# State-space preparation in single-tile pieces over four feed-forward groups, with a buffer of its own for normalised rows

## The chip, the cores and the metric

The kernel runs on one core of a Trainium2 chip. The time is device microseconds of one execution, median of several runs. Its engines are TensorE (PE), VectorE (DVE), ScalarE (ACT), GpSimd (POOL) and the DMA queue of SyncE (SP). Each engine takes its instructions in program order; a wait on a semaphore holds everything behind it on that engine.

## The reference, cut to what matters

The input is 8 sequences of 1024 rows of 128 numbers, float32. Four residual stages follow one another:

```python
x = x + attn_a(layernorm(x))   # attention
x = x + ffn(layernorm(x))      # first feed-forward pass
x = x + attn_b(layernorm(x))   # state-space stage
x = x + ffn(layernorm(x))      # second pass, same weights
```

```python
# ffn: one shared and eight routed experts, two of them weighted by a gate
out = sum(cw[:, e] * (silu(x @ w1a[e]) * (x @ w1b[e])) @ w2[e] for e in experts)
# attn_b: what the preparation below belongs to
zxbcdt = x @ W_in.T
dt = softplus(zxbcdt[..., -4:] + dt_bias);  decay = exp(-dt * exp(A_log))
xBC = silu(causal_conv4(zxbcdt[..., 256:768]) + conv_b)   # xs, Bm, Cm
# then a scan over 1024 rows, a gate, a norm and W_out
```

## The kernel before

A tile is 128 rows; there are 64 (NT), 8 for each sequence (T). The feed-forward stage takes 4 tiles at a time (G4), a group; a pass has 16 groups (NG), called 0 to 15 here. A group has nine slots, p = 0 to 8 (NX), one for each expert. In a slot TensorE runs `e_hidden` for the expert three slots ahead (six matmuls of 512 columns, in three-product float32r form, mm3 at L286) and `e_output` for the expert of the slot (three more). Around it ACT takes Silu of the first half (`e_silu`, three ahead), VectorE multiplies and weighs (`e_multiply`, `e_weigh`, three ahead), ACT rounds the result to its high half (`e_high`, one ahead), POOL subtracts to make the low half (`e_low`, one ahead). Two sets of hidden banks in PSUM alternate, so `e_hidden` waits for the Silu and the weighing of two experts before.

In the same slots the next groups' rows are made: at p = 0 VectorE takes the statistics of the group after next (`e_rows`), at p = 1 POOL raises the variance to the power -1/2 (`e_power`), at p = 2 ACT normalises four tiles in one piece (`e_rows`, L622) into `fxn`, at p = 3 TensorE transposes them, and VectorE steps through the gate of the next group in small instructions (`chain`, `next_chain` in `e_group`). The last group but one has no group after next, the last has no next.

On each engine `e_group` has a hook: `beside(n_after, p)`, called in each slot after the slot's `e_hidden` on TensorE, after `e_silu` on ACT, after `e_weigh` on VectorE, after `e_low` on POOL. In the first pass the last two groups, 14 (n_after 1) and 15 (n_after 0), are called with `m_first`, which prepares sequence 0 of the state-space stage in these places. The other groups after the first two run in a hardware loop of two groups an iteration (Fori). What sets the order of the work is thus written out by hand.

The preparation goes in two halves of four tiles (HT) for each of the first two sequences, b = 0 and 1:

- VectorE `m_norm_half` (L1319): four statistics, four aggregations, the variance plus epsilon `ve`; POOL `m_rows_power` (L356) makes `rstd`; VectorE `m_norm_half_3` (L1331) makes `nmean`; ACT `m_rows_norm` (L545) normalises four tiles into `xn` (L550).
- For b = 0 only: TensorE `m_rows_t2` (L905) transposes four tiles; ACT `m_rows_both` (L553) copies them to `xT2`; TensorE `m_project` (L935) makes B or C rows in PSUM bank 7 and `m_steps` (L915) the four time steps of each row; VectorE `m_softplus` (L1339) turns these into `dtv` and `av` in 17 small steps around one ACT exponential (`m_softplus_exp`); TensorE `m_sums` (L923) sums `av`; ACT `m_decays` (L567) takes two exponentials, `dec` and `ea`; TensorE `m_decay_t` turns `ea`, ACT `m_decay_rows` copies it to `dT`, and SP writes it to DRAM and broadcasts it back for the scan.
- The convolution: ACT `m_last_tap` (L579), three VectorE taps (`m_tap`, L1378), ACT `m_conv_silu`.

Before, VectorE's `m_first` puts `m_norm_half(0, p)` in slots 0 and 1 of group 14 and `m_norm_half(1, p - 4)` in slots 4 and 5; ACT's puts the four-tile normalisations in slots 1, 2, 6 and 7; the projection and the steps are in slot 7. In group 15 stand softplus (slots 1 to 3), taps (0 to 2 and 5 to 7), sums (4), exponentials (5) and decay rows (6). `fxn`, the feed-forward stage's normalised rows, is the first half of `xn`, so `m_first` on VectorE waits for the last feed-forward transposes (`f_tr`) before it touches `xn`.

Of the kernel before, what the change touches and what calls it, by code (L numbers as in the profile page):

```python
# [13 lines left out]
def hybrid_block_kernel(nc: bass.Bass, Q: bass.AP, rot_w: bass.AP, scale: bass.AP, bias: bass.AP,  # L14
# [15 lines left out]
    B, S, D = Q.shape  # L30
    P = 128
# [5 lines left out]
    G4 = 4  # L37
# [13 lines left out]
    with ctx:  # L51
# [153 lines left out]
        cwB = part(0, [2, NE, GT])  # L205
        fxn = xn[:, 0:G4, :]
        fxf = xTf[:, 0:GT]
# [147 lines left out]
        def _(pool):  # L355
# [6 lines left out]

            def m_first(n_after, p):
                if (n_after, p) in ((1, 0), (1, 1)):
                    m_rows_power(0, p)
                if (n_after, p) in ((1, 4), (1, 5)):
                    m_rows_power(1, p - 4)

# [24 lines left out]
            def e_group(g, par, n_after, beside=None):  # L393

                for p in range(NX):
                    if p + 1 < NX or n_after > 0:
                        e_low(g, p, par)
                    if beside is not None:
                        beside(n_after, p)
                    if p == 4 and n_after > 0:  # L400
                        e_shares_lo(g + 1)
                    if p == 1 and n_after > 1:
                        e_power(g + 2)
                    if p == 6 and n_after > 1:
                        e_rows_lo(g + 2, par)
# [138 lines left out]
        def _(act):  # L544
            def m_rows_norm(b, hf):  # L545
# [52 lines left out]

            def m_first(n_after, p):
                if n_after == 1:  # L600
                    if p in (1, 2):
                        m_rows_norm(0, p - 1)
                    if p in (4, 5):
                        m_rows_both(0, p - 4, 0)
                    if p in (6, 7):
                        m_rows_norm(1, p - 6)
                    if p == 8:
                        m_last_tap(0, 0, 0)
                else:
                    if p == 0:  # L610
                        m_softplus_exp(0)
                    if p == 3:
                        m_conv_silu(0, 0, 0)
                        m_last_tap(0, 0, 1)
                    if p == 5:
                        m_decays(0, 0)
                    if p == 6:
                        m_decay_rows(0)
                    if p == 8:
                        m_conv_silu(0, 0, 1)  # L620

# [58 lines left out]
            def e_group(k, g, par, first, n_after, beside=None):  # L680
                for p in range(NX):
# [16 lines left out]
                    if beside is not None:  # L698
                        beside(n_after, p)
                if n_after == 0:  # L700
# [99 lines left out]
            def experts(k):  # L800
# [12 lines left out]
                e_group(k, g0 + 1, 1, False, 2)  # L813
                with act.Fori(1, NG // 2 - 1) as i:
                    e_group(k, g0 + 2 * i, 0, False, 2)
                    e_group(k, g0 + 2 * i + 1, 1, False, 2)
                e_group(k, g0 + NG - 2, 0, False, 1, m_first if k == 0 else None)
                e_group(k, g0 + NG - 1, 1, False, 0, m_first if k == 0 else None)

# [84 lines left out]
        def _(pe):  # L904
# [41 lines left out]

            def m_first(n_after, p):
                if n_after == 1:
                    if p == 3:
                        pe.wait_ge(s["f_xh"], NG)  # L950
                        pe.wait_ge(s["m_pad"], 4)
                        m_rows_t2(0, 0)
                    if p == 5:
                        m_rows_t2(0, 1)
                    if p == 7:
                        pe.wait_ge(s["f_cw"], NG)
                        m_project(0, 0, 0, 0)
                        m_steps(0, 0)
                else:
                    if p == 4:  # L960
                        m_project(0, 0, 1, 0)
                        m_sums(0, 0)
                    if p == 6:
                        m_decay_t(0)

# [55 lines left out]
            def e_group(g, par, first, n_after, beside=None):  # L1021
                for p in range(NX):
                    if p + 3 < NX or n_after > 0:
                        e_hidden(g, p, par)
                    if beside is not None:
                        beside(n_after, p)
                    if p == 1 and not first:
# [141 lines left out]
            def experts(k):  # L1169
# [15 lines left out]
                e_group(g0 + 1, 1, False, 2)  # L1185
                with pe.Fori(1, NG // 2 - 1) as i:
                    e_group(g0 + 2 * i, 0, False, 2)
                    e_group(g0 + 2 * i + 1, 1, False, 2)
                e_group(g0 + NG - 2, 0, False, 1, m_first if k == 0 else None)
                e_group(g0 + NG - 1, 1, False, 0, m_first if k == 0 else None)  # L1190

# [126 lines left out]
        def _(dve):  # L1318
            def m_norm_half(b, hf):  # L1319
                q = b * 2 + hf  # L1320
                h = slice(hf * HT, (hf + 1) * HT)
                for t in range(hf * HT, (hf + 1) * HT):
                    dve.bn_stats(stats[:, t, :], X[:, b * T + t, :]).then_inc(s["m_bn"], 1)
# [5 lines left out]
                dve.tensor_scalar(ve[:, h], mv[:, h, 1], EPS, None, ALU.add).then_inc(s["m_ve"], 1)  # L1329

            def m_norm_half_3(b, hf):  # L1331
# [58 lines left out]

            def m_first(n_after, p):
                if n_after == 1:
                    if p == 0:
                        for par in range(2):
                            dve.memset(xT2[:, par, 0:PADW], 0.0).then_inc(s["m_pad"], 1)
                        dve.wait_ge(s["f_tr"], NG)
                        dve.memset(xn[:, :, 0:1], 1.0).then_inc(s["m_pad"], 1)
                        dve.memset(dT[:, 0:1], 0.0).then_inc(s["m_pad"], 1)
                    if p in (0, 1):
                        m_norm_half(0, p)  # L1400
                    if p in (1, 2):
                        m_norm_half_3(0, p - 1)
                    if p in (4, 5):
                        m_norm_half(1, p - 4)
                    if p in (5, 6):
                        m_norm_half_3(1, p - 5)
                    if p == 8:
                        m_softplus(0, 0, 0, 2)
                else:
                    if p in (0, 1, 2):  # L1410
                        m_tap(0, 0, 0, p)
                    if p in (1, 2, 3):
                        m_softplus(0, 0, 5 * p - 3, 5 * p + 2)
                    if p in (5, 6, 7):
                        m_tap(0, 0, 1, p - 5)

# [117 lines left out]
            def e_group(k, g, par, first, n_after, turn, beside=None):  # L1534
# [14 lines left out]
                for p in range(NX):  # L1549
# [16 lines left out]
                    if beside is not None:  # L1566
                        beside(n_after, p)
                    if p == 0 and n_after > 1:
# [210 lines left out]
            def experts(k):  # L1779
# [17 lines left out]
                e_group(k, g0 + 1, 1, False, 2, 0)  # L1797
                with dve.Fori(1, NG // 2 - 1) as i:
                    e_group(k, g0 + 2 * i, 0, False, 2, i)
                    e_group(k, g0 + 2 * i + 1, 1, False, 2, i)  # L1800
                e_group(k, g0 + NG - 2, 0, False, 1, NG // 2 - 1, m_first if k == 0 else None)
                e_group(k, g0 + NG - 1, 1, False, 0, NG // 2 - 1, m_first if k == 0 else None)

# [148 lines left out]
```

## Time and profile before

| | us |
|---|---|
| median of 3 runs | 1561.36 (1557.55 to 1563.18) |
| the profiled execution | 1556.93 |
| its span, first to last instruction | 1555.1 |
| TensorE busy in the span | 1441.1 (93%) |
| VectorE busy | 1128.7 (73%) |
| ACT busy | 902.7 (58%) |
| POOL busy | 753.1 (48%) |

The attention stage runs to about 345 us of the span, the first feed-forward pass from there to 732.6, the state-space stage to about 1188, the second pass to 1550. Groups begin at the matmul of the bias (L1007): group 12 at 624.60, 13 at 647.94, 14 at 670.90, 15 at 705.35; the state-space stage's first matmul (L1202) starts at 732.62. In the second pass group 14 begins at 1513.62 and group 15 at 1533.67; its last output ends at 1550.31. A busy TensorE is not one at its peak: the ends of matmuls are modelled, and an instruction's time overlaps the next one's. Idle time in the views is put down to the instruction that released the waiting one.

### The profile page before, as it was taken

What the parts mean: (1) busy time and instruction counts of PE and PEld (TensorE: products, weight loads), DVE (VectorE), ACT (ScalarE), POOL (GpSimd) and SP (SyncE); (2) the same over time, 40 slices, a digit from 0 to 9 for tenths busy, and PEclk for the clock granted to TensorE, in tenths of its full rate; (3) what the DMA queues carried; (4) which work ended last, traced back from release to release, by engine and by line L of the source; (5) the groups of instructions that cost most, each with busy time, mean ns of one, the idle gap of its engine ahead of it and who ended that gap; (6) DMA issues with size and microseconds to landing.
All of it is one profiled execution on the core that took longest, in us unless ns stands there. A gap on an engine that the chain in (4) does not pass through costs nothing. (4 is left out here: it accounts for less than half of the span.)

```text
span 1555.1 us, 28557 instructions
## 1 busy us (share of the span) xinstructions
PE 1441.1 (93%) x7836; PEld 1191.1 (77%) x7836; DVE 1128.7 (73%) x3201; ACT 902.7 (58%) x1773; POOL 753.1 (48%) x802
## 2 busy tenths in 40 slices
PE   4999999999999999977999999999998999999998
PEld 4888888887777777765887878788876777777776
DVE  5677776777777777775777776776776777777775
ACT  3555555566666666665455455455445676676665
POOL 1210000126666566653455454544565666666665
PEclk9999999999999999999999999999999999999999
DMA  6000000013132133121011101101102232232232
GB/s 173 4 1 0 0 0 0 0 56 110 56 109 109 55 108 109 57 107 55 8 49 56 41 15 55 55 1 55 56 0 69 103 124 97 89 120 103 87 115 75
DMA packets 42263, 96.44 MB, mean 62 GB/s; under 512 B 4499, under 2 KB 24394, under 8 KB 41162
## 3 DMA queue, kind: packets, MB, share of 16 engines
q1 hardware_dynamic: 37964, 92.95, 17.1%
q10 hardware_dynamic: 4222, 2.60, 0.6%
q8 instruction: 32, 0.52, 0.1%
q14 instruction: 45, 0.37, 0.1%
HBM read 90.68 MB, written 4.85 MB: 61 GB/s over the span
## 5 line engine op out<-in xcount | busy, mean ns | idle before, releaser
L385 POOL TENSOR_TENSOR kl<-AF,kh 128x512 fp32r<-128x512 f32 x288 | 371.6, 1291 | 235.0 <-ACT kh L673 234.9
L1510 DVE SCALAR_TENSOR_TENSOR PS<-PS,b1n,AF 128x512 f32<-128x512 f32 x256 | 193.8, 757 | 122.8 <-ACT AF L664 118.5
L288 PE MATMUL PS<-AR,w1h 128*128 128x512 f32 x576 | 235.5, 409 | 18.7 <-DVE AF L1525 17.8
L664 ACT ACTIVATE AF<-PS,b1n 128x512 f32<-128x512 f32 x288 | 197.5, 686 | 95.0 <-PE PS L290 94.9
L290 PE MATMUL PS<-AR,w1l 128*128 128x512 f32 x576 | 228.4, 396 | 0.0
L289 PE MATMUL PS<-AR,w1h 128*128 128x512 f32 x576 | 228.0, 396 | 0.0
L673 ACT ACTIVATE kh<-AF 128x512 fp32r<-128x512 f32 x288 | 181.3, 629 | 55.8 <-PE PS L290 47.5
L1525 DVE TENSOR_TENSOR AF<-PS,AF 128x512 f32<-128x512 f32 x256 | 176.8, 691 | 10.6
L288 PEld LDWEIGHTS PS<-AR,w1h 128*128 128x128 f32 x576 | 108.7, 189 | 68.0 <-DVE AF L1525 43.3
L1202 PE MATMUL PS<-wt,AF 128*128 128x256 f32 x512 | 134.5, 410 | 0.0
L288 PE MATMUL PS<-kh,w2h 128*128 128x512 f32 x288 | 122.3, 425 | 10.2 <-POOL kl L385 10.1
L290 PEld LDWEIGHTS PS<-AR,w1l 128*128 128x128 f32 x576 | 108.9, 189 | 25.9
L1116 PEld LDWEIGHTS PS<-AF 128*128 128x128 f32 x1024 | 122.8, 192 | 3.9
L289 PEld LDWEIGHTS PS<-AR,w1h 128*128 128x128 f32 x576 | 109.2, 190 | 21.7
L1116 PE MATMUL PS<-AF 128*128 128x128 f32 x1024 | 124.7, 275 | 0.0
L761 ACT ACTIVATE AF<-PS,nbias 128x1024 f32<-128x1024 f32 x64 | 71.4, 1115 | 81.9 <-DVE nbias L1686 81.7
L1682 DVE TENSOR_REDUCE nmx<-PS 128x1 f32<-128x1024 f32 x64 | 78.3, 1224 | 50.5 <-PE PS L290 49.6
L290 PE MATMUL PS<-kh,w2l 128*128 128x512 f32 x288 | 114.0, 396 | 0.0
L289 PE MATMUL PS<-kl,w2h 128*128 128x512 f32 x288 | 113.7, 395 | 0.0
L1202 PEld LDWEIGHTS PS<-wt,AF 128*128 128x128 f32 x512 | 99.9, 205 | 12.7
L626 ACT ACTIVATE xn<-X,fnm,frs 128x128 f32 (+1 forms) x128 | 52.7, 482 | 82.1 <-DVE fnm L1436 82.1
L504 POOL TENSOR_TENSOR xD<-y,xD 128x256 f32<-128x256 f32 x56 | 40.8, 728 | 115.3 <-DVE y L1830 115.3
(274 smaller groups left out, 3123.9 us busy)
## 6 DMA issues: line engine op xcount, KB each, us to landing
AF<-cw_rows SPq DMA_DIRECT2D x128, 512.0 KB, 5.4
AF<-decay_rows SPq DMA_DIRECT2D x8, 2048.0 KB, 7.2
X<-in_L_attn_a_Q_dram SPq DMA_DIRECT2D x8, 512.0 KB, 3.9
out_dram<-X SPq DMA_DIRECT2D x16, 256.0 KB, 2.3
AF<-in_L_ffn_rw_dram ACTq DMA_DIRECT2D x1, 1024.0 KB
AF<-in_L_ffn_rw_dram ACTq DMA_DIRECT2D x1, 512.0 KB
cw_rows<-cwT SPq DMA_DIRECT2D x32, 16.0 KB
AF<-in_L_attn_b_W_in_dram ACTq DMA_DIRECT2D x1, 384.0 KB
```

What stands on the lines that cost most here:

```text
L288: pe.matmul(dst, ah, bh, start=start, stop=False)
L289: pe.matmul(dst, ah, bl, start=False, stop=False)
L290: return pe.matmul(dst, al, bh, start=False, stop=stop)
L385: pool.tensor_tensor(gl[:, o, :], gw[:, p % 3, :], fp(gh[:, o, :]), ALU.subtract).then_inc(s["f_lo"], 1)
L664: act.activation(sil[:, o, :], PS[:, 2 * o, :], ACT.Silu, bias=b1[:, ORD[p], 0:1]).then_inc(s["f_s"], 1)
L673: act.activation(gh[:, o, :], gw[:, p % 3, :], ACT.Copy).then_inc(s["f_hi"], 1)
L761: act.activation(Pr[:, t % 2, :], PS[:, 2 * (t % 2):2 * (t % 2) + 2, :], ACT.Exp, bias=nbias[:, t:t + 1], accum_out=lsum[:, t:t + 1]).then ...
L1116: m = pe.matmul(PS[:, 6 + t % 2, 0:D], PT[:, t % 2, k * P:(k + 1) * P], vf[:, k, :], start=(k == 0), stop=(k == T - 1))
L1202: pe.matmul(PS[:, 2, 0:DI], xT2[:, par, c], wt[:, w, :], start=(w == 0), stop=(w == PAD))
L1510: m = dve.scalar_tensor_tensor(gw[:, 0, :] if p == 0 else h, h, b1[:, ORD[p], 1:2], sil[:, o, :], ALU.add, ALU.mult)
L1525: dve.tensor_tensor(gw[:, p % 3, :], PS[:, 2 * o + 1, :], cwB[:, par, e, :], ALU.mult).then_inc(s["f_w"], 1)
L1682: dve.tensor_reduce(nmx[:, t:t + 1], PS[:, 2 * (t % 2):2 * (t % 2) + 2, :], AX.XY, ALU.max, negate=True).then_inc(s["a_nm"], 1)
```

## The change

The hook is called with a group number j from 0 to 3, for groups 12 to 15, and the slot; `m_first` on each engine is a new list of places in these 36 slots (slot = 9 j + p). The four groups are written out in place of the loop's last iteration and the two groups behind it. Statistics are taken one tile in a slot from slot 0 on, with an aggregation in each fifth slot (4, 9, 14, 19) and `nmean` three slots later; ACT normalises one tile in a slot (from slots 8, 13, 22 and 26); transposes are at slots 16 and 18, projection and steps at 20, softplus at 21 and 23 to 27 (three steps a slot), the first taps at 26 to 28, sums at 28, second projection and exponentials at 29, the decay transpose at 30, decay rows at 31, the second taps at 31 to 33, the last Silu of the convolution at 34. `fxn` becomes a buffer of its own, and VectorE's wait for `f_tr` goes.

```diff
-        fxn = xn[:, 0:G4, :]
+        fxn = sb("fxn", [P, G4, D])
...
# POOL
+            def m_first(j, p):
+                for at, (b, hf) in (((0, 5), (0, 0)), ((1, 1), (0, 1)), ((1, 6), (1, 0)), ((2, 2), (1, 1))):
+                    if (j, p) == at:
+                        m_rows_power(b, hf)
...
-                        beside(n_after, p)
+                        beside(g - (NG - 4), p)
...
-                with pool.Fori(1, NG // 2 - 1) as i:
+                with pool.Fori(1, NG // 2 - (2 if k == 0 else 1)) as i:
...
-                e_group(g0 + NG - 2, 0, 1, m_first if k == 0 else None)
-                e_group(g0 + NG - 1, 1, 0, m_first if k == 0 else None)
+                if k == 0:
+                    for j in range(4):
+                        e_group(NG - 4 + j, j % 2, min(2, 3 - j), m_first)
...
# ACT
-                for t in range(hf * HT, (hf + 1) * HT):
+                for t in (hf * HT + c for c in some):
...
+            def m_first(j, p):
+                slot = j * NX + p
+                for at, b, hf in ((8, 0, 0), (13, 0, 1), (22, 1, 0), (26, 1, 1)):
+                    if at <= slot < at + HT:
+                        m_rows_norm(b, hf, (slot - at,))
+                if (j, p) == (1, 8):
+                    m_rows_both(0, 0, 0)
+                if (j, p) == (2, 1):
+                    m_rows_both(0, 1, 0)
+                if (j, p) == (2, 3):
+                    m_last_tap(0, 0, 0)
+                if (j, p) == (2, 4):
+                    m_softplus_exp(0)
+                if (j, p) == (3, 2):
+                    m_decays(0, 0)
+                if (j, p) == (3, 3):
+                    m_conv_silu(0, 0, 0)
+                    m_last_tap(0, 0, 1)
+                if (j, p) == (3, 4):
+                    m_decay_rows(0)
+                if (j, p) == (3, 7):
+                    m_conv_silu(0, 0, 1)
...
# TensorE
+            def m_first(j, p):
+                if (j, p) == (1, 7):
+                    pe.wait_ge(s["f_xh"], NG)
+                    pe.wait_ge(s["m_pad"], 4)
+                    m_rows_t2(0, 0)
+                if (j, p) == (2, 0):
+                    m_rows_t2(0, 1)
+                if (j, p) == (2, 2):
+                    pe.wait_ge(s["f_cw"], NG)
+                    m_project(0, 0, 0, 0)
+                    m_steps(0, 0)
+                if (j, p) == (3, 1):
+                    m_sums(0, 0)
+                if (j, p) == (3, 2):
+                    m_project(0, 0, 1, 0)
+                if (j, p) == (3, 3):
+                    m_decay_t(0)
...
# VectorE
+            def m_first(j, p):
+                slot = j * NX + p
+                if slot == 0:
+                    for par in range(2):
+                        dve.memset(xT2[:, par, 0:PADW], 0.0).then_inc(s["m_pad"], 1)
+                    dve.memset(xn[:, :, 0:1], 1.0).then_inc(s["m_pad"], 1)
+                    dve.memset(dT[:, 0:1], 0.0).then_inc(s["m_pad"], 1)
+                for at, b, hf in ((0, 0, 0), (5, 0, 1), (10, 1, 0), (15, 1, 1)):
+                    if at <= slot < at + HT:
+                        m_norm_stats(b, hf, (slot - at,))
+                    if slot == at + HT:
+                        m_norm_aggr(b, hf)
+                    if slot == at + 7:
+                        m_norm_half_3(b, hf)
+                if slot == 21:
+                    m_softplus(0, 0, 0, 2)
+                if 23 <= slot <= 27:
+                    m_softplus(0, 0, 3 * slot - 67, 3 * slot - 64)
+                if slot in (26, 27, 28):
+                    m_tap(0, 0, 0, slot - 26)
+                if slot in (31, 32, 33):
+                    m_tap(0, 0, 1, slot - 31)
```

`m_norm_stats` and `m_norm_aggr` are the two halves of `m_norm_half`, which still exists for the later sequences. TensorE, ACT and VectorE have the same change of the loop and of the calls of `e_group` as POOL.

## Rows read from the trace of the kernel before

**Rows 1.** Stretches, in us: length; PE, PEld, DVE, ACT, POOL busy (instructions); clock, DMA.

```profile
624.60:647.94 23.34, 22.40 (x104) 17.32 (x102) 17.93 (x51) 15.53 (x28) 14.99 (x13) 1.00 0.27 91
647.94:670.90 22.96, 22.14 (x103) 17.29 (x102) 17.61 (x49) 15.47 (x28) 14.98 (x13) 1.00 0.26 92
670.90:705.35 34.45, 26.55 (x117) 19.67 (x116) 21.61 (x76) 20.06 (x41) 16.66 (x14) 0.95 0.17 62
705.35:732.62 27.27, 18.70 (x72) 13.10 (x72) 18.22 (x37) 16.29 (x26) 10.31 (x8) 0.94 0.05 11
1513.62:1533.67 20.05, 20.05 (x91) 16.08 (x90) 14.28 (x27) 13.16 (x21) 12.81 (x10) 1.00 0.36 120
1533.67:1550.31 16.64, 14.90 (x63) 10.89 (x61) 9.67 (x14) 8.57 (x13) 10.32 (x8) 1.00 0.05 16
```

**Rows 2.** TensorE's waits, 670.9 to 732.7: waiter, released by, us in total, times, longest.

```profile
PE PS L288 <- POOL kl L385: 8.5, 6, 2.9
PE PS L927 <- DVE av L1373: 3.2, 1, 3.2
PE PS L288 <- DVE AF L1525: 2.4, 2, 2.2
PE PS L933 <- ACT ea L572: 1.7, 1, 1.7
```

**Rows 3.** ACT's timeline, 678 to 708: start, us, instruction, idle time before it and releaser.

```profile
678.61 1.65 ACT L550 ACTIVATE xn<-X,nmean,rstd 128x127 f32<-128x127 f32 x4 [4.50 <-DVE nmean L1336]
...
706.39 1.28 ACT L565 ACT_TABLE_LOAD   x1
```

**Rows 4.** By line, 673.5 to 732: count, busy us, mean ns, idle before.

```profile
L1510 DVE SCALAR_TENSOR_TENSOR PS<-PS,b1n,AF 128x512 f32<-128x512 f32 x13 | 9.8, 753 | 17.7 <-ACT AF L664 17.7
L1525 DVE TENSOR_TENSOR AF<-PS,AF 128x512 f32<-128x512 f32 x14 | 9.7, 691 | 1.1
L664 ACT ACTIVATE AF<-PS,b1n 128x512 f32<-128x512 f32 x14 | 9.6, 686 | 6.2 <-PE PS L290 6.2
...
L550 ACT ACTIVATE xn<-X,nmean,rstd 128x127 f32<-128x127 f32 x16 | 6.6, 481 | 8.4 <-DVE nmean L1336 8.4
...
L1323 DVE BATCH_NORM_STATS2 stats<-X 128x6 f32<-128x128 f32 x16 | 3.5, 278 | 0.0
...
L945 PE MATMUL PS<-AF,wx 128*128 128x512 f32 x4 | 2.4, 687 | 0.0
...
L919 PE MATMUL PS<-wdt,AF 128*128 128x4 f32 x16 | 1.8, 248 | 0.0
...
L1327 DVE BATCH_NORM_AGGREGATE mv<-stats 128x2 f32<-128x6 f32 x16 | 1.5, 157 | 0.2
...
L1329 DVE TENSOR_SCALAR ve<-mv 128x4 f32<-128x4 f32 x4 | 1.4, 350 | 0.1
...
L1364 DVE SCALAR_TENSOR_TENSOR sp<-sp 128x32 f32<-128x32 f32 x7 | 1.3, 189 | 0.2
...
L912 PE MATMUL PS<-mk,xn 128*128 128x128 f32 x8 | 1.2, 276 | 0.5 <-ACT xn L550 0.5
```

**Rows 5.** TensorE's timeline at full clock, the first state-space tiles.

```profile
738.83 1.02 PE L945 MATMUL PS<-AF,wx 128*128 128x512 f32 x2
739.69 0.59 PE L1246 MATMUL PS<-xw,AF 128*128 128x256 f32 x2
```

**Rows 6.** TensorE's waits in groups 12 and 13, 624.6 to 670.9.

```profile
PE PS L288 <- DVE AF L1525: 0.8, 2, 0.5
PE PS L985 <- DVE X L1531: 0.8, 2, 0.4
```

**Rows 7.** Timeline of all engines, 693.4 to 694.8.

```profile
693.43 1.25 POOL L385 TENSOR_TENSOR kl<-AF,kh 128x512 fp32r<-128x512 f32 x1
...
693.83 0.89 DVE L1329 TENSOR_SCALAR ve<-mv 128x4 f32<-128x4 f32 x1
...
694.79 1.01 POOL L361 TENSOR_TENSOR rstd<-ve,half 128x4 f32<-128x4 f32 x1
```

More of the change, by code:

```diff
@@ L544, in _, with m_rows_norm @@
         def _(act):
-            def m_rows_norm(b, hf):
+            def m_rows_norm(b, hf, some=range(HT)):
                 q = b * 2 + hf
@@ L698, in e_group @@
                     if beside is not None:
-                        beside(n_after, p)
+                        beside(g - (NG - 4), p)
                 if n_after == 0:
@@ L813, in experts @@
                 e_group(k, g0 + 1, 1, False, 2)
-                with act.Fori(1, NG // 2 - 1) as i:
+                with act.Fori(1, NG // 2 - (2 if k == 0 else 1)) as i:
                     e_group(k, g0 + 2 * i, 0, False, 2)
                     e_group(k, g0 + 2 * i + 1, 1, False, 2)
-                e_group(k, g0 + NG - 2, 0, False, 1, m_first if k == 0 else None)
-                e_group(k, g0 + NG - 1, 1, False, 0, m_first if k == 0 else None)
+                if k == 0:
+                    for j in range(4):
+                        e_group(k, NG - 4 + j, j % 2, False, min(2, 3 - j), m_first)
+                else:
+                    e_group(k, g0 + NG - 2, 0, False, 1)
+                    e_group(k, g0 + NG - 1, 1, False, 0)
             experts(0)
@@ L1025, in e_group @@
                     if beside is not None:
-                        beside(n_after, p)
+                        beside(g - (NG - 4), p)
                     if p == 1 and not first:
@@ L1185, in experts @@
                 e_group(g0 + 1, 1, False, 2)
-                with pe.Fori(1, NG // 2 - 1) as i:
+                with pe.Fori(1, NG // 2 - (2 if k == 0 else 1)) as i:
                     e_group(g0 + 2 * i, 0, False, 2)
                     e_group(g0 + 2 * i + 1, 1, False, 2)
-                e_group(g0 + NG - 2, 0, False, 1, m_first if k == 0 else None)
-                e_group(g0 + NG - 1, 1, False, 0, m_first if k == 0 else None)
+                if k == 0:
+                    for j in range(4):
+                        e_group(NG - 4 + j, j % 2, False, min(2, 3 - j), m_first)
+                else:
+                    e_group(g0 + NG - 2, 0, False, 1)
+                    e_group(g0 + NG - 1, 1, False, 0)
             experts(0)
@@ L1318, in _, with m_norm_stats, m_norm_aggr @@
         def _(dve):
-            def m_norm_half(b, hf):
+            def m_norm_stats(b, hf, some=range(HT)):
+                for t in (hf * HT + c for c in some):
+                    dve.bn_stats(stats[:, t, :], X[:, b * T + t, :]).then_inc(s["m_bn"], 1)
+            def m_norm_aggr(b, hf):
                 q = b * 2 + hf
                 h = slice(hf * HT, (hf + 1) * HT)
-                for t in range(hf * HT, (hf + 1) * HT):
-                    dve.bn_stats(stats[:, t, :], X[:, b * T + t, :]).then_inc(s["m_bn"], 1)
                 dve.wait_ge(s["m_bn"], q * (HT + 1) + HT)
@@ L1329, in m_norm_half @@
                 dve.tensor_scalar(ve[:, h], mv[:, h, 1], EPS, None, ALU.add).then_inc(s["m_ve"], 1)
+            def m_norm_half(b, hf):
+                m_norm_stats(b, hf)
+                m_norm_aggr(b, hf)
             def m_norm_half_3(b, hf):
@@ L1389, in m_tap @@
                                              bcv[:, hf, k, 0:d], ALU.mult, ALU.add).then_inc(s["m_cn"], 1)
[L1391 to L1415, printed above, removed]
+            def m_first(j, p):
[9 more added lines that the diff above has]
+                    if slot == at + HT:
+                        m_norm_aggr(b, hf)
+                    if slot == at + 7:
[8 more added lines that the diff above has]
+                    m_tap(0, 0, 1, slot - 31)
             def e_rows(k, g):
@@ L1566, in e_group @@
                     if beside is not None:
-                        beside(n_after, p)
+                        beside(g - (NG - 4), p)
                     if p == 0 and n_after > 1:
@@ L1797, in experts @@
                 e_group(k, g0 + 1, 1, False, 2, 0)
-                with dve.Fori(1, NG // 2 - 1) as i:
+                with dve.Fori(1, NG // 2 - (2 if k == 0 else 1)) as i:
                     e_group(k, g0 + 2 * i, 0, False, 2, i)
                     e_group(k, g0 + 2 * i + 1, 1, False, 2, i)
-                e_group(k, g0 + NG - 2, 0, False, 1, NG // 2 - 1, m_first if k == 0 else None)
-                e_group(k, g0 + NG - 1, 1, False, 0, NG // 2 - 1, m_first if k == 0 else None)
+                if k == 0:
+                    for j in range(4):
+                        e_group(k, NG - 4 + j, j % 2, False, min(2, 3 - j), NG // 2 - 2 + j // 2, m_first)
+                else:
+                    e_group(k, g0 + NG - 2, 0, False, 1, NG // 2 - 1)
+                    e_group(k, g0 + NG - 1, 1, False, 0, NG // 2 - 1)
             experts(0)
```

48 lines of the change are left out of this document (3 added, 45 removed).

## The prediction

> **What bounds the kernel now.** I cut the profile at the places where the program changes its work: at the first output matmul of each feed-forward group (the bias, L1007), and read busy time by engine in each piece [rows 1]. The first two lines are groups 12 and 13 of the first feed-forward pass, the next two groups 14 and 15, in which the state-space preparation is done, the last two groups 14 and 15 of the second pass, which do the same expert work with nothing beside it. Groups 12 and 13 are TensorE's: 22.40 of 23.34 us and 22.14 of 22.96 busy, granted clock 1.00. Groups 14 and 15 take 34.45 and 27.27 us where their twins take 20.05 and 16.64. So the preparation costs 14.40 + 10.63 = 25.0 us, and TensorE is busy for only 26.55 and 18.70 us of it.
>
> What TensorE waits for in those two groups is the second view [rows 2]: 8.5 us for POOL's low halves, 3.2 for VectorE's `av`, 2.4 for the weighted hidden units, 1.7 for `ea`, together 15.8. POOL is only the messenger. ACT's timeline [rows 3] shows where it begins: at 678.61 ACT normalises four tiles in one piece, after 4.50 us in which it stood in its own queue waiting for `nmean`. The high half that POOL and TensorE need, and the next Silu, stood behind that instruction. Over the two groups ACT waits 8.4 us this way [rows 4]. So this is a stall of in-order queues, not a full engine: VectorE is busy 21.61 of 34.45 us, ACT 20.06 [rows 1].
>
> **The change, part by part.** No arithmetic is removed. The sixteen statistics, sixteen normalisations, four powers, the taps and softplus are issued as before, no DMA is added or put elsewhere in SP's queue; only their slots and waits change.
>
> *What must stay on TensorE.* A projection's two matmuls hold the engine 0.86 us at full clock: the next instruction starts that long after [rows 5]. Two of them: 1.7. The sixteen step matmuls are busy 1.8, the eight transposes 1.2 [rows 4]; the end of each lot overlaps its follower by 0.16, as in [rows 5], so 1.65 and 0.9. The sums and the decay transpose are seven small instructions that I put at a transpose's 0.15 each, 1.0 in all. That is 5.3 us. The floor for groups 12 to 15 is 23.34 + 22.96 + 20.05 + 16.64 + 5.3 = 88.3 us, against 108.0 before [rows 1]. The ceiling of the gain is 19.7 us.
>
> *The normalised rows' own buffer* takes away VectorE's wait for the last transposes. There is no stall at that place, and so no time: it only allows the early start.
>
> *Normalising one tile a slot.* A piece costs ACT 0.41 us (6.6 us for sixteen, [rows 4]) beside 15.5 us of work in a 23 us group [rows 1]. Its first piece of each half waits for `nmean`, issued one slot earlier by VectorE. Behind it stand the next high half and Silu; TensorE stands behind those. In groups 12 and 13 VectorE may be a few tenths late there, and I charge 0.3 once. If VectorE were a whole slot late, this would be the old wait again.
>
> *VectorE in groups 12 and 13.* It is busy 17.93 and 17.61 us [rows 1]. Added are sixteen statistics of 0.22 us (3.5 in all), four aggregations of 0.38 plus 0.17 for the variance, and the small `nmean` [rows 4], some 3 us a group: 21 of 23, so no saturation on average. But these groups have a place without slack: TensorE already waits 0.8 us in two groups for weighted units and 0.8 for the add into X [rows 6], at the start of a group, where VectorE also makes the next group's rows. What is put ahead of that is on the path. In group 12 that is three statistics in slots 0 to 2, 0.66, with the fills 0.7. In group 13 it is an aggregation (0.55), two statistics (0.44) and about 0.5 carried over from the slots before, 1.5. Bounds: nothing, if the old waits swallow it, and some 3 us a group, if all that is added lands there.
>
> *POOL's powers*, 1.01 us each [rows 7], fall in slots where POOL waits; POOL is busy 15.0 of 23 us [rows 1]. The one in slot 6 of group 13 stands ahead of a low half. It lies inside what I charged, and would cost 1.01 if that cover is gone.
>
> *Group 14.* 20.05 plus transposes, one projection and steps (0.45 + 0.86 + 1.65) is 23.0. ACT's Exp needs a table load of 1.28 us [rows 3] and Silu one back, as before, now with a normalisation in the slot: I charge 0.7, between nothing and the 1.28.
>
> *Group 15.* 16.64 plus projection and sums (0.86 + 1.0) is 18.5. Two waits stay. The sums need the last softplus step, which VectorE now does one slot ahead of them. After the hidden matmuls of that slot come Silu 0.69, multiply 0.75, weigh 0.69 and three steps of 0.19: 2.7 us [rows 4]. TensorE's own work until the sums is one expert, 2.1 us (20.05 over nine slots, less a little for the work between them, [rows 1]). So 0.6 if VectorE is on time. It is not: in this slot and the one before, a tap, which I put at a multiply's 0.75, joins them: 0.75 + 0.69 + 0.57 + 0.75 is 2.8 us a slot against 2.1. I take 2.2; bounds 0.6 and the old 3.2 [rows 2]. The wait for `ea` was 1.7 [rows 2]; the exponentials come three slots earlier, TensorE reaches it with more to do, and I take 0.5. But now Silu's table must come back before the last experts, not behind them; a load is 1.28, and 0.5 of it is left on the path. Sum 3.2, group 15 at 21.7 us. The decay rows leave no later before the group's end than now, so the state-space stage begins as it does.
>
> *The sum.* 23.34 + 0.7, 22.96 + 0.45 + 1.5 + 0.3, 23.0 + 0.7, 21.7: 24.04 + 25.21 + 23.7 + 21.7 = 94.7 us against 108.0, a gain of 13.3. The profiled execution took 1556.93 us with a span of 1555.1; it is 4.4 us under the median of 1561.36. The same gain from the median gives 1548.
>
> **A rule that speaks against it.** At 693.83 a variance step of four elements took 0.89 us instead of 0.17, and ended 0.04 us after a POOL subtraction that had begun before it; the four in these groups average 0.35 [rows 4, 7]. The Trainium skill, "SBUF — State Buffer", section "Who interferes with whom", says that VectorE and GpSimd share a port pair as an exclusive lock, and that a VectorE instruction with two SBUF inputs or in a two-port mode is held until GpSimd's ends. The trace agrees with it in that row. By the row, the four variance steps lose 0.7 us in all, and the sum stands as it is. By the rule taken for every exposed piece the gain would be gone; that is the second rival.
>
> **The rivals.**
> *All is hidden.* Every addition falls into old waits and TensorE does its own work alone: the floor, 19.7 us less, 1541.7. For it: 15.8 us of waits is there to swallow pieces of 0.2 to 0.4. Against it: TensorE's waits at the starts of groups 12 and 13 [rows 6], which leave no room there.
> *VectorE's small steps are held by POOL.* The variance, `nmean` and softplus now lie in fourteen pieces, each open to one POOL subtraction of 1.25 us; the row lost 0.72. All fourteen losing a full 1.1 would take 15.4 us, and leave 1563.5; half of them, 1555.8. For it: POOL is busy 15 of 23 us in groups 12 and 13, against 10.31 of 27.27 in group 15 now. Against it: a held step costs only where VectorE is last, and three of the four groups have room.
> *The end doesn't move.* Group 15's chain of softplus, sums, exponentials and last taps stays as long as it was, 27.27 instead of 21.7: 1553.7. For it: the chain is serial and VectorE's slots are full before it. Against it: it starts three slots earlier.
> *Slower: TensorE's clock.* The granted clock is 0.95 and 0.94 in the two stalled groups and 1.00 in their twins [rows 1]: about a tenth of the time at the lower of the two levels (1.2 and 2.4 GHz), after the longest waits. If many short waits, spread over four groups, kept it there, a whole group would cost twice its 20.05 us of work. The gain of 13.3 turns into a loss of 7.8 at 21.1 us, a little over one whole group at the lower level; groups 14 and 15 both would give 1548 + 20.05 + 16.64 = 1585. Against it: waits of over 2 us vanish.
>
> **How the numbers follow.** About 0.5%, 7.8 us, is what a measurement of this kernel can tell from none. Forecast 0.58 (its own range 1544 to 1552), all hidden 0.12, held by POOL 0.16, the end stays 0.09, clock 0.05. Faster: the first two, less 0.02 for the forecast's upper edge, with half of the end and a fifth of POOL, 0.76. Slower: the clock, 0.05. Within: the rest, 0.19. The range of 1541 to 1556 takes in the floor, the end that stays and half of the POOL case.
>
> **What would show it.** Right: groups 14 and 15 near 24 and 22 us; no ACT wait for `nmean` over 1 us; TensorE's wait for POOL under 3 us; groups 12 and 13 one to three us longer, with TensorE waiting for VectorE at their starts. Wrong: group 13 over 27 us, VectorE's `nmean` and softplus steps averaging 0.6 us, a granted clock under 0.95 in any of the four, or a wait for `av` over 3 us.

## The result, and the profile after

| | before | after |
|---|---|---|
| median | 1558.88 us (6 runs, 1554.73 to 1563.18) | 1545.70 us (6 runs, 1543.78 to 1549.49) |
| profiled execution | 1556.93 | 1545.83 |
| its span | 1555.1 | 1544.0 |

The ratio is 0.9916, with an interval of 0.9895 to 0.9937: faster by 0.8%, 13.2 us between the medians. A second set of runs gave 1546.83 against 1557.94, 0.9925 (0.9909 to 0.9941), 11.1 us.

The first view of after is the table by stretch, cut at the same output matmuls as [rows 1], with the same columns. Groups 12 to 15:

```profile
627.06:650.17 23.11, 22.20 (x103) 17.24 (x102) 19.78 (x67) 15.65 (x29) 15.92 (x13) 1.00 0.25 93
650.17:675.04 24.87, 23.25 (x111) 17.77 (x111) 20.95 (x73) 18.64 (x38) 16.96 (x15) 1.00 0.26 86
675.04:700.91 25.87, 24.20 (x112) 17.84 (x110) 18.82 (x47) 18.04 (x32) 13.81 (x11) 1.00 0.24 83
700.91:723.31 22.40, 17.18 (x73) 11.83 (x71) 15.45 (x27) 14.26 (x26) 10.24 (x8) 1.00 0.17 70
```

They take 96.25 us against 108.02: groups 14 and 15 lost 8.58 and 4.87, group 12 lost 0.23, group 13 grew by 1.91. Clock 1.00 in all four. The span fell by 11.1: 11.8 in these groups, 1.8 behind them (822.5 to 820.7 us from the state-space stage on), and 2.5 the other way ahead of them, since group 12 starts at 627.06 instead of 624.60; that last part is treated under the hardware below.

TensorE's waits in the four groups, with the columns of [rows 2], and ACT's for `nmean`:

```profile
PE PS L288 <- POOL kl L384: 3.2, 5, 0.9
PE PS L288 <- DVE AF L1538: 2.4, 5, 0.6
PE PS L934 <- DVE av L1389: 2.3, 1, 2.3
PE PS L991 <- DVE X L1544: 0.9, 2, 0.5
PE PS L288 <- DVE AF L1523: 0.5, 1, 0.5
...
ACT xn L553 <- DVE nmean L1352: 0.4, 1, 0.4
```

Though counted over four groups now, the 8.5 us for POOL's `kl` are 3.2, with POOL as busy in the four groups as before (56.94 us), and ACT's 8.4 us for `nmean` [rows 4] are 0.4. The 1.7 us for `ea` are gone. The wait for `av` is 2.3 instead of 3.2. No stall longer than 2.3 us is left.

By line, with the columns of [rows 4], the sixteen normalisations and the small steps:

```profile
L553 ACT ACTIVATE xn<-X,nmean,rstd 128x127 f32<-128x127 f32 x16 | 7.8, 486 | 0.4 <-DVE nmean L1352 0.4
L1352 DVE SCALAR_TENSOR_TENSOR nmean<-mv,rstd 128x4 f32<-128x4 f32 x4 | 2.3, 570 | 0.0
L1341 DVE TENSOR_SCALAR ve<-mv 128x4 f32<-128x4 f32 x4 | 2.0, 494 | 0.1
```

The variance steps, 350 ns before, now average 494 ns, `nmean` 570 ns against 422. Two of the four variance steps, three of the four `nmean` and three single steps of softplus end 0.01 to 0.05 us behind a subtraction of POOL, as in [rows 7]; e5 looks at that.

### The profile page after: what moved, and what is told of

The parts are those of the page before. It is cut to its first block and busy times, and to the rows that moved or that the text cites. A ratio compares the mean times of both kernels' runs of the same rounds, so it can differ in the third digit from the quotient of the medians.

```text
span 1544.0 us, 28374 instructions
## 1 busy us (share of the span) xinstructions
PE 1438.5 (93%) x7836; PEld 1189.0 (77%) x7836; DVE 1129.5 (73%) x3201; ACT 901.5 (58%) x1773; POOL 752.7 (49%) x802
## 5 line engine op out<-in xcount | busy, mean ns | idle before, releaser
L629 ACT ACTIVATE fxn<-X,fnm,frs 128x128 f32 (+1 forms) x128 | 52.7, 482 | 82.7 <-DVE fnm L1449 82.7
```

## The experiments

The first seven (e1 to e7) were each run once, with a profile, so their verdicts rest on the stretches of that profile; the last two (e8, e10) were timed in five rounds. Group 15 differs by 2.9 us between two profiles of the changed kernel (22.40 and 25.33, the second shown under the rivals below), so a difference there is weak evidence; groups 12 to 14 sum to 73.85 and 73.83 in the same two. "Group times" are those of groups 12, 13, 14 and 15, cut as above.

**The buffer alone (e1).** Before, with the separate buffer and without the wait; nothing is moved.

```diff
-        fxn = xn[:, 0:G4, :]
+        fxn = sb("fxn", [P, G4, D])
...
-                        dve.wait_ge(s["f_tr"], NG)
```

> The kernel before, with only the normalised rows of the feed-forward stage in a buffer of their own and VectorE's wait for the last transposes taken out. Theory (the cost was ACT's queue standing behind nmean, and the serial chain at the end): nothing changes; groups 12 to 15 take 108.0 us within 0.3, ACT waits about 8.4 us for nmean. Rival (the shared buffer held the preparation back): group 14 gets shorter than 34.45 us by over 1.

It gave 23.33, 22.95, 34.50 and 24.80. Group 14 and ACT's wait for `nmean` are those of before, as the stretch and then the wait show:

```profile
670.26:704.76 34.50, 26.64 (x117) 19.55 (x116) 21.62 (x76) 20.06 (x41) 16.63 (x14) 0.95 0.18 62
```

```profile
ACT xn L550 <- DVE nmean L1336: 8.4, 3, 4.5
```

So the buffer gives no time by itself, as expected of group 14. The sum, 105.6, was missed in group 15: its wait for `av` is 0.8 us here and 3.2 before, with no edit to that place. The steps of softplus that POOL holds differ between the two: the one at L1366 took 1.14 us before and 0.19 here. So a difference of 2.5 us in group 15 between single profiles can come without any edit there. It also makes the 4.87 us that group 15 lost uncertain: from e1's 24.80 it would be 2.4.

**The normalisation spread, the chain of softplus left late (e2).** After, with the transposes, projection, softplus, sums and decays at the slots that they had before.

```diff
# TensorE
-                if (j, p) == (1, 7):
+                if (j, p) == (2, 3):
...
-                if (j, p) == (2, 2):
+                if (j, p) == (2, 7):
...
-                if (j, p) == (3, 1):
+                if (j, p) == (3, 4):
# VectorE
-                if 23 <= slot <= 27:
-                    m_softplus(0, 0, 3 * slot - 67, 3 * slot - 64)
+                if slot in (28, 29, 30):
+                    m_softplus(0, 0, 5 * slot - 138, 5 * slot - 133)
```

> The changed kernel with the normalisation spread as it is, but transposes, projections, steps, softplus, taps, sums, exponentials and decay rows in the slots of the kernel before. Theory (two separate stalls: normalisation in group 14, the serial chain in group 15): group 14 falls to about 24 us as in the changed kernel, group 15 stays at 27.3, groups 12 to 15 near 99, which is 9 of the 12 us gained. Rival (the gain comes from giving the whole preparation more room): group 14 stays over 30, and the four groups over 104.

Groups 14 and 15:

```profile
672.06:695.96 23.90, 23.70 (x117) 18.95 (x116) 16.42 (x38) 15.74 (x30) 13.78 (x11) 1.00 0.28 89
695.96:725.51 29.55, 21.48 (x71) 14.90 (x72) 18.13 (x37) 17.33 (x29) 10.24 (x8) 0.78 0.02 8
```

Group 14 is full: TensorE is busy 23.70 of 23.90 us. Spreading the normalisation alone takes it from 34.45 to 23.90. Group 13 pays 1.58 of it (24.54). Group 15 got no shorter, 29.55, with TensorE waiting 2.9 us there for weighed units and 3.0 for `av`, at a clock of 0.78. The sum is 101.1, between the 99 of the theory and the rival's 104. By these sums the gain divides into about 7 us by the spread and 4.8 by the earlier chain. The second part is uncertain: some of it is the clock that e2 lost, and against the changed kernel's second profile, with a sum of 99.16, it is 1.9.

**Four tiles at once, at the early slots (e3).** After, with the statistics and normalisations of a half in one piece each.

```diff
-                    if at <= slot < at + HT:
-                        m_norm_stats(b, hf, (slot - at,))
+                    if slot == at + 3:
+                        m_norm_stats(b, hf)
...
-                    if at <= slot < at + HT:
-                        m_rows_norm(b, hf, (slot - at,))
+                    if slot == at:
+                        m_rows_norm(b, hf)
```

> The changed kernel with four statistics in one slot (the one before the aggregation) and four normalisations in one slot (the first of each four), everything else in its place. Theory (what counts is that ACT meets nmean already made, not the size of the pieces): groups 12 to 15 take 96 to 98 us, ACT waits under 1.5 us for nmean. Rival (the single-tile pieces carry the gain): each of the four pieces of 1.65 us on ACT costs TensorE what it is longer, 1.2, and the four groups take 101 or more.

TensorE's waits in the four groups:

```profile
PE PS L288 <- POOL kl L384: 4.3, 5, 1.7
PE PS L288 <- DVE AF L1538: 1.7, 4, 0.6
PE PS L1013 <- ACT AF L681: 1.6, 2, 0.9
```

and ACT's for `nmean`:

```profile
ACT xn L553 <- DVE nmean L1352: 0.4, 1, 0.4
```

It gave 23.95, 24.71, 27.88 and 21.06, sum 97.60. ACT waits 0.4 us for `nmean`, as in after. TensorE waits 4.3 for POOL instead of 3.2, and 1.6 for a copy of ACT at the end of a group (L681), which is not in after's list. So small pieces are worth 1.4 us here (2.7 lost in groups 12 to 14, 1.3 won in group 15, where the wait for `av` is 1.2), and are not what the gain is made of.

**Small pieces without a lead (e4).** After, with ACT's normalisations at the slots in which VectorE issues `nmean`, one, one, five and four slots sooner than in after.

```diff
-                for at, b, hf in ((8, 0, 0), (13, 0, 1), (22, 1, 0), (26, 1, 1)):
+                for at, b, hf in ((7, 0, 0), (12, 0, 1), (17, 1, 0), (22, 1, 1)):
```

> The changed kernel with ACT's single-tile normalisations from slots 7, 12, 17 and 22, the slot in which VectorE makes nmean, in place of 8, 13, 22 and 26. Theory (the lead is what counts): ACT waits 1.5 to 2 us for nmean four times, 6 to 8 us in all against 0.4, and groups 12 to 15 take 98 to 102 us. Rival (small pieces are harmless wherever they stand): ACT's wait is not seen by TensorE and the four groups take 96.3 within 0.5.

Groups 12 to 14, and ACT's wait over the four groups:

```profile
624.83:648.96 24.13, 22.36 (x103) 17.11 (x101) 19.64 (x67) 15.69 (x30) 15.95 (x13) 1.00 0.27 89
648.96:676.39 27.43, 24.11 (x111) 17.78 (x111) 21.12 (x75) 18.12 (x37) 16.92 (x14) 1.00 0.23 79
676.39:704.50 28.11, 25.08 (x112) 19.16 (x109) 17.68 (x42) 19.48 (x35) 13.86 (x12) 0.94 0.20 76
```

```profile
ACT xn L553 <- DVE nmean L1352: 7.7, 4, 2.4
```

Group times 24.13, 27.43, 28.11 and 23.94, sum 103.61, 7.4 us over after. The old wait is back, 7.7 us in four, though the pieces are single tiles. The expectation for the wait was right, that for the groups too low by 1.6: the lower clock (0.94 and 0.90 in the last two) came on top. Of the 7.4 us, 5.8 lie in groups 12 to 14, which take 79.67 against 73.85; the 1.5 in group 15 come behind much the same waits as in after (2.0 us for `av` against 2.3, 2.6 for POOL in both), at the lower clock, and are within what two profiles of after differ by. This is the experiment that settles the cause: of the 6.9 us that groups 12 to 14 gained (80.75 to 73.85), 5.8 hang on the slots of lead between `nmean` on VectorE and the instruction of ACT that waits for it, with what the lower clock of group 14 adds. For sequence 1 the edit also puts ACT's pieces beside other work, four and five slots sooner; that was not tried apart.

**Two scratch rows of softplus in PSUM (e5).** After, with rows 2 and 6 of the scratch `sp` of sequence 0 in a free part of PSUM; arithmetic and order are the same.

```diff
+                if key[1] not in (2, 6):
+                    return sp[key]
+                lo = 384 + 8 * key[1]
+                return PS[:, 6, lo:lo + T * H].rearrange("p (c h) -> p c h", c=T)
...
-                        m = dve.tensor_tensor(sp[:, 5], sp[:, 2], sp[:, 4], ALU.mult)
+                        m = dve.tensor_tensor(sc[:, 5], sc[:, 2], sc[:, 4], ALU.mult)
```

> The changed kernel with two of the softplus scratch rows of sequence 0 in PSUM bank 6, so that ten of its steps have at most one SBUF input. Theory (POOL's subtractions hold VectorE steps with two SBUF inputs): these ten steps last 0.17 to 0.20 us each (reciprocal 0.35) in place of 1.08, 0.81 and three in 1.10; the wait for av falls from 2.3 to between 0.5 and 1.5 us and groups 14 and 15 shrink by 1 to 2.5 us together from 48.3. Rival (these steps are long for another reason, or VectorE's lateness comes from its ordinary work): the steps keep lasting 0.8 to 1.1 us, the wait stays at 2 us or more.

VectorE and POOL around three steps of softplus, first after, then with the rows in PSUM (start, us, instruction, idle time before it):

```profile
694.48 1.28 POOL L384 TENSOR_TENSOR kl<-AF,kh 128x512 fp32r<-128x512 f32 x1 [1.62 <-ACT kh L676]
...
694.99 0.81 DVE L1370 TENSOR_SCALAR sp<-sp 128x32 f32<-128x32 f32 x1
...
695.96 1.29 POOL L384 TENSOR_TENSOR kl<-AF,kh 128x512 fp32r<-128x512 f32 x1 [0.20 <-ACT kh L676]
...
696.22 1.08 DVE L1374 TENSOR_TENSOR sp<-sp 128x32 f32<-128x32 f32 x1
```

```profile
694.85 1.28 POOL L394 TENSOR_TENSOR kl<-AF,kh 128x512 fp32r<-128x512 f32 x1 [1.62 <-ACT kh L687]
...
695.36 0.18 DVE L1382 TENSOR_SCALAR sp<-PS 128x32 f32<-128x32 f32 x1
...
695.97 0.19 DVE L1386 TENSOR_TENSOR sp<-PS,sp 128x32 f32<-128x32 f32 x1
...
696.33 1.30 POOL L394 TENSOR_TENSOR kl<-AF,kh 128x512 fp32r<-128x512 f32 x1 [0.20 <-ACT kh L687]
696.73 0.95 DVE L1388 TENSOR_TENSOR PS<-sp 128x32 f32<-128x32 f32 x1
```

In after the first step ends at 695.80, 0.04 us behind POOL's subtraction, the second at 697.30, 0.05 behind the next. With an input in PSUM the first runs beside the subtraction and takes 0.18, and the second, begun beside the same subtraction, takes 0.19. The step at 696.73 squares an operand that still lies in SBUF, and is held until POOL ends, 0.05 behind it. The first held step in after reads only one operand from SBUF, so two such inputs, the expectation's reason, can't be what held it. The Trainium skill, "SBUF — State Buffer", section "Who interferes with whom", has the rule that these rows bear out: GpSimd and VectorE's second port pair exclude each other, and an instruction of VectorE with at most one SBUF input, outside the two-port modes, does not contend. Whether that first step ran in a two-port mode no run here shows.

Group 14 fell from 25.87 to 25.09, and the wait for `av` from 2.3 to 1.8, less than expected; group 15 took 23.54, at a clock of 0.93. The sum, 96.64, is no shorter, against the expectation. The lock is real by the instruction; by the 0.8 and the 0.5 it costs some 1 us, which one profile's sum, with group 15 as it varies, does not show.

**No table load (e6).** After, with the one exponential of softplus for sequence 0 taken as a Tanh, and the series that follows rewritten for it (u = (1 − t)/(3 + t), as many steps as before).

```diff
-                act.activation(sp[:, 2], sp[:, 1], ACT.Exp).then_inc(s["m_ex1"], 1)
+                    act.activation(sp[:, 2], sp[:, 1], ACT.Tanh, scale=-0.5).then_inc(s["m_ex1"], 1)
```

 Theory (the two table loads in slots 22 and 23 are what made group 14 2.2 us longer than forecast): group 14 falls from 25.9 to 24 us within 0.5, its waits from 1.6 us to under 0.5, the sums are reached about as late. Rival (VectorE's three softplus steps a slot make it longer): group 14 stays over 25.2.

ACT in group 14, after (start, us, instruction):

```profile
689.46 1.28 ACT L568 ACT_TABLE_LOAD   x1
690.75 0.23 ACT L568 ACTIVATE sp<-sp 128x32 f32<-128x32 f32 x1
690.89 0.62 ACT L676 ACTIVATE kh<-AF 128x512 fp32r<-128x512 f32 x1
691.52 1.28 ACT L667 ACT_TABLE_LOAD   x1
692.82 0.69 ACT L667 ACTIVATE AF<-PS,b1n 128x512 f32<-128x512 f32 x1
```

and the same place with Tanh, then its last two groups:

```profile
687.35 0.23 ACT L569 ACTIVATE sp<-sp 128x32 f32<-128x32 f32 x1 [0.50 <-DVE sp L1369]
687.49 0.61 ACT L679 ACTIVATE kh<-AF 128x512 fp32r<-128x512 f32 x1
688.01 0.67 ACT L670 ACTIVATE AF<-PS,b1n 128x512 f32<-128x512 f32 x1
```

```profile
672.46:696.28 23.82, 23.74 (x111) 18.00 (x110) 18.88 (x47) 15.47 (x30) 13.75 (x11) 1.00 0.27 90
696.28:720.77 24.49, 19.30 (x73) 13.35 (x71) 15.43 (x27) 14.25 (x26) 10.22 (x8) 0.90 0.20 79
```

From the small activation to the next Silu it is 0.66 us instead of 2.07, and the load ahead of it, 1.28, is gone too. Group 14 falls by 2.05, from 25.87 to 23.82, and TensorE is busy in all but 0.08 of it. That is what the detour cost. The Trainium skill, "ScalarE: Activation LUTs", section "What ACT_TABLE_LOAD costs", adds a drain of about 1.38 us to each load of 1.283. Two switches at that price would be 5.3 us, an estimate from the page. These rows show the load, 1.28, and no drain: two loads, the activation and the copy between them take 3.36 us from 689.46 to 692.82, and the measurement decides. Group 15 took 24.49, at a clock of 0.90, so the sum is as in after, 96.28.

**Softplus ready a slot earlier (e7).** After, with four steps a slot in slots 23 to 26 instead of three in 23 to 27.

```diff
-                if 23 <= slot <= 27:
-                    m_softplus(0, 0, 3 * slot - 67, 3 * slot - 64)
+                if 23 <= slot <= 26:
+                    m_softplus(0, 0, 4 * slot - 90, 4 * slot - 86)
```

> The changed kernel with four softplus steps a slot in slots 23 to 26 in place of three in 23 to 27. Theory (the wait for av is softplus ending one slot before the sums): the wait of 2.3 us falls under 0.5, group 14 gains at most 0.7 from the fuller slots, groups 14 and 15 together go from 48.3 to 46.5 us within 0.7. Rival (VectorE is simply full there): what the wait loses comes back as waits for weighed units, and the two groups stay within 0.5 of 48.3.

Group 15, and TensorE's second projection in it:

```profile
701.26:721.56 20.30, 16.82 (x73) 11.98 (x71) 14.73 (x24) 14.44 (x26) 10.23 (x8) 1.00 0.21 78
```

```profile
708.10 1.12 PE L952 MATMUL PS<-AF,wx 128*128 128x512 f32 x2 [1.21 <-DVE AF L1401]
```

The wait for `av` is gone and group 15 takes 20.30, 2.1 less; group 14 takes 26.23, 0.4 more. Half of that wait comes back one slot later, as 1.21 us at the second projection, which must wait for VectorE's taps (L1401) to have read the bank of the first. Sum 94.54.

**The three together (e8), then the second projection a slot later (e10).** E8 is e5, e6 (Tanh for all eight sequences) and e7 in one. E10 moves, in e8, the second projection and what hangs on it by one slot:

```diff
-                if (j, p) == (3, 2):
-                    m_project(0, 0, 1, 0)
                 if (j, p) == (3, 3):
+                    m_project(0, 0, 1, 0)
                     m_decay_t(0)
...
-                if slot in (31, 32, 33):
-                    m_tap(0, 0, 1, slot - 31)
+                if slot in (32, 33, 34):
+                    m_tap(0, 0, 1, slot - 32)
```

> The three together, with Tanh for all eight sequences. Theory: groups 14 and 15 together take 44 to 45.5 us in place of 48.3, and the state-space stage loses seven pairs of table loads on ACT, which no wait of TensorE names as its cause, so nothing to 4 us there; the median falls by 3 to 7 us below the changed kernel's 1545.7, to 1539 to 1543. Rival (the waits only change places): 1545 within 2.

> The kernel with Tanh, the scratch rows in PSUM and four softplus steps a slot, and with the second projection one slot later (slot 30), the last tap and the three taps behind it moved along. Theory (TensorE's 1.3 us of waiting before the second projection in that kernel is VectorE's third tap one slot before it): the wait goes, group 15 takes 19 to 20 us in place of 21.1, groups 12 to 15 91 to 92.5, and the median lies 3 to 7 us under the changed kernel's beside it. Rival (the end of the group is bound by ACT's table load and the low halves): group 15 stays at 20.5 or more.

Group 15 of e8, and groups 14 and 15 of e10:

```profile
698.68:719.75 21.07, 17.48 (x72) 12.47 (x71) 14.87 (x24) 14.50 (x26) 10.24 (x8) 0.96 0.23 88
```

```profile
674.96:698.82 23.86, 23.79 (x111) 17.99 (x110) 18.80 (x50) 15.46 (x30) 13.82 (x11) 1.00 0.28 90
698.82:718.06 19.24, 16.87 (x73) 11.90 (x72) 15.04 (x24) 14.26 (x26) 10.26 (x8) 1.00 0.23 89
```

E8 sums to 92.89, with the projection's wait of 1.3 still there; median 1542.63 (1539.92 to 1546.41), 0.9898 (0.9876 to 0.9919) of the kernel before. That interval overlaps the changed kernel's, so by the time alone e8 is not shown to be faster than it. What the seven pairs of table loads saved in the state-space stage are worth is not shown either: from that stage on e8 takes 824.6 us and e10 823.4, within the spread of the others. E10 sums to 91.05, 2.7 above the floor of 88.3; median 1539.79 (1538.20 to 1543.29), 0.9880 (0.9863 to 0.9898), 7.0 us under the changed kernel's 1546.83 on the same chip, and its interval lies below that one's (0.9909 to 0.9941). It is faster than the kernel before and than the changed kernel. What is left in its group 15 is POOL's share of the tail: 2.0 us of the 2.3 that TensorE waits there.

## Why the prediction was right

The direction, the place and the mechanism held. 1548 was forecast from a median of 1561.36; of the 13.3 us of gain, 13.2 are there between the medians, and the predicted range holds the time. That close agreement is luck: the four groups of the profiles lost 11.8, not 13.3, the second set of runs gave 11.1, and the kernel before has a median of 1558.88 over six runs where the forecast started from 1561.36. By step:

| step | forecast | measured | off |
|---|---|---|---|
| group 12 | 24.04 | 23.11 | −0.9 |
| group 13 | 25.21 | 24.87 | −0.3 |
| group 14 | 23.7 | 25.87 | +2.2 |
| group 15 | 21.7 | 22.40 | +0.7 |
| sum | 94.7 | 96.25 | +1.6 |

*The stall of ACT's queue*, the step on which all hangs, was right: 8.4 us to 0.4, and e4 shows that the lead does it. The cut into single tiles is worth 1.4 over the four groups (e3).

*Group 12* was charged 0.7 for statistics ahead of the next group's rows, and got 0.2 shorter. Two things swallowed it. The variance step of the next rows (`fve`) starts 4.56 us after the group's start, 4.54 before, with one extra statistic (0.29) and the fills ahead of it, where the forecast had counted three statistics: what was added took up gaps between VectorE's instructions. And `fnm`, which ACT needs, ends with a subtraction of POOL in either kernel, 7.07 us after the group's start in both:

```profile
632.82 1.29 POOL L384 TENSOR_TENSOR kl<-AF,kh 128x512 fp32r<-128x512 f32 x1
...
633.53 0.60 DVE L1449 SCALAR_TENSOR_TENSOR fnm<-fmv,frs 128x4 f32<-128x4 f32 x1
```

It ends at 634.13, 0.02 behind the subtraction; before, it ended at 631.67, 0.01 behind one. The lower bound of the term, nothing, was the truth. Whether the gaps closed because the groups are written out now and not looped was not tried alone.

*Group 13* was right in place and nearly in size: `fve` starts 5.20 us after the group's start instead of 4.34, and TensorE waits 0.4 to 0.6 us three times.

*Group 14* is the step that failed, by its size. The detour to Exp's table and back was charged 0.7, "between nothing and the 1.28", and cost 2.05 (e6). Without it the group takes 23.82 where the rest of the sum is 23.0. So of the 2.2 that are off, 1.35 are the detour, and 0.8 TensorE's own added work, which was put too low: it is busy all the time there. In truth that work was 1.3 too low, because the second lot of transposes, charged to this group at 0.45, runs at the end of group 13 (674.69 to 675.04 in after); group 13 held them within its 24.87. The bound on the detour was wrong: it took one load as the most that the detour could cost, when the path holds two, with a small activation and a copy between them. From the first load's start to the next Silu is 3.36 us, and the true upper end was that, less the copy's 0.62, which is due anyway: 2.7.

*Group 15* came within 0.7 in this profile; in the second one of the same kernel it took 25.33, so the close figure is in part luck. The wait for the sums was forecast at 2.2 and is 2.3; that for `ea` at 0.5 and is not there. The load was charged 0.5; no row prices it alone here. POOL's tail, four waits of 0.3 to 0.9 at the last experts, is 2.6 us; the twin of the second pass, and so the 16.64, has 1.7 of it.

*The rivals.* "All is hidden" fell with TensorE's waits, though e10 comes within 2.7 us of its floor. "Held by POOL" is real by the instruction: `nmean` averages 570 ns, close to the 0.6 that I had named, and single steps of softplus take 0.8 to 1.1, though its 17 steps average 0.35. Yet the steps are seldom the last to come, and e5 frees only about 1 us. "The end doesn't move" fell: e2 shows what it would have been, 29.55. The clock's rival did not come at its size, but did in small: in the second profile of the changed kernel group 15 is

```profile
701.10:726.43 25.33, 20.31 (x73) 14.43 (x72) 15.42 (x27) 14.25 (x26) 10.22 (x8) 0.86 0.18 68
```

with the same 2.3 us of wait for `av`, and 2.93 us longer than in the first at 1.00. The four groups take 99.16 there, outside the 96.3 within 2 that was expected of this second profile. By my own sign, a clock under 0.95 in one of the four, that would have counted as wrong, and one profile alone would not have told.

*The other signs.* ACT's longest wait for `nmean` is 0.4, as named, and group 15 is near 22 in the first profile. Missed were group 14 (25.87, not near 24), TensorE's wait for POOL (3.2, not under 3) and group 12, which was to get one to three us longer and got 0.2 shorter; TensorE does wait for VectorE at the starts of both groups.

## What to carry to other kernels

In kernels with hand-ordered queues, look for the instruction that stands waiting ahead of ready work, and give its producer a slot of lead; the pieces need not be small. When an activation needs another table, price the whole detour from the first load to the next useful activation, not one load, and look for a function that shares the set. A wait taken away uncovers the next: read the same view again after each step.

## What the hardware showed beyond that

*The clock keeps part of a stall's price, and not always.* Of the five profiles of after and its variants with a wait of 1.8 to 2.3 us for `av` one has group 15 at a granted clock of 1.00 (22.40 us), the others, e5, e4, e6 and the second profile of after, at 0.93, 0.90, 0.90 and 0.86 (23.54, 23.94, 24.49 and 25.33). In e7 and e10, without that wait, it is 1.00; with one of 1.2 in e3 1.00, with one of 1.3 in e8 0.96. The slow part lies right behind the wait. Two matmuls there, first in after, then in its second profile:

```profile
707.08 0.39 PE L289 MATMUL PS<-kl,w2h 128*128 128x512 f32 x1
707.31 0.39 PE L290 MATMUL PS<-kh,w2l 128*128 128x512 f32 x1
```

```profile
708.47 0.63 PE L289 MATMUL PS<-kl,w2h 128*128 128x512 f32 x1
708.90 0.63 PE L290 MATMUL PS<-kh,w2l 128*128 128x512 f32 x1
```

They follow one another at 0.23 us in the first and at 0.43 in the second, where they do so until the projection at 711.88, and at 0.23 again behind it. So at the lower of the two levels, 1.2 GHz, TensorE spends some of that group in some executions, behind a wait of two us; why not in all is open.

*The start differs by 2.4 us.* In the profiles group 12 begins either at about 624.5 us (before, e1 to e4, e6) or at about 627 (after, its second profile, e5, e7, e8, e10). The difference arises at 20 to 32 us of the span, far from the change. First before, then after, in that stretch:

```profile
20.00:32.00 12.00, 11.20 (x57) 8.97 (x58) 7.96 (x19) 7.25 (x19) 0.00 (x0) 1.00 0.46 132
```

```profile
20.00:32.00 12.00, 11.36 (x42) 8.79 (x42) 7.06 (x19) 6.21 (x17) 0.00 (x0) 1.00 0.42 125
```

TensorE is busy as long, with 42 instructions instead of 57: the first matmuls of 512 columns follow one another at 0.43 us until 22.8 us before and until 27.7 after, and at 0.23 once they run on from there, though the column shows 1.00. From the state-space stage on the profiles spread from 820.5 to 825.6 us; only e8 and e10 have an edit there. Outside the four groups the twelve profiles differ by up to 6.5 us (1444.9 in e3, 1451.4 in e8), as much as several of the edits are worth; it is why the verdicts on e1 to e7 rest on the four groups and not on single times.
